# The norm chain behind attention, for rows 0 to 511 step by step inside attention's second half, for the others inside the feed-forward loops

## The edit

Both `out_projection` and the `norms` behind the two attentions, and the stage `Router`, are gone; a class `Tail` holds the chain as single steps for four chains k (two layers, two halves). Chains 0 and 2 (rows 0 to 511) are put into the attention's steps of units 8 to 15: their TensorE parts take slots of the ring of banks that the maxima use, and their norms run on DVE. Chains 1 and 3 are put into the first nine units of `Ffn0` and `Ffn1`, which start on rows 0 to 511 as soon as TensorE has issued the attention. In the second attention the router's half for rows 0 to 511 follows chain 2. `Ffn1` takes its first units in another order: expert 0 and 1 on rows 0 to 511, then both on the other rows. Many tiles move to other addresses.

```diff
+        side_at = tstart[PAIRS] + pv_lag + 4
+        ring += [(side_at + at, 3, kind, i) for at, kind, i in (RING1 if causal else RING0)]
...
+    FEATURES = 30
+    EXPONENT, ROWS, SPREAD = 34, 41, (43, 44, 45, 46)
+    RING0 = [(0, "turn", 0), (2, "product", 0), (3, "product", 1), (FEATURES, "features", 0)]
+    RING1 = RING0 + [(EXPONENT - 1, "logits", 0), (ROWS, "router rows", 0)] + [(at, "spread", i) for i, at in enumerate(SPREAD)]
...
+        def vector(self, dve, k, at, slot):
+            if 5 <= at < 9:
+                self.stat_of(dve, k, 0, at - 5)
+            if at == 9:
+                self.means(dve, k, 0)
+            if 13 <= at < 17:
+                self.scale(dve, k, at - 13)
+            if 14 <= at < 18:
+                self.add(dve, k, at - 14)
+            if 17 <= at < 21:
+                self.stat_of(dve, k, 1, at - 17)
+            if at == 21:
+                self.means(dve, k, 1)
+            if 25 <= at < 29:
+                self.normal(dve, k, at - 25)
+            if k == 2:
...
+                if at == EXPONENT:
+                    Router.logits_less_max(dve, 0, slot["logits", 0])
+                if at == EXPONENT + 2:
+                    Router.probabilities(dve, 0)
+                if at == EXPONENT + 3:
+                    Router.weights(dve, 0)
...
     class Ffn1(Stage):
...
             for k in range(NK1 + DLAG):
-                if HEAD <= k < NK1:
+                if k < NK1:
                     gate_up(pe, k)
+                if k == 0:
+                    pe.wait_ge(att1.attn_ready, 2 * PAIRS)
+                    tail1.tensor_turn(pe, 3, 2)
+                if k == 1:
+                    for i in range(2):
+                        tail1.tensor_product(pe, 3, i, 2 + i)
+                if k == FEAT1:
+                    pe.wait_ge(Tail.scaled, 16)
+                    for c in range(NC):
+                        tail1.tensor_features(pe, 3, c, 2 + c)
+                if k == GATE1:
+                    tail1.wait_slot(pe, 3, "features", 0)
+                    Router.logits(pe, 1, 2)
...
                 if k >= DLAG:
                     down(k - DLAG)
+                if k == ROWS1:
+                    Router.rows(pe, 1, 3)
+                    pe.wait_ge(s_rs, 2 * RSTEPS)
+                    for e in range(E1):
+                        if e >= 2:
+                            pe.wait_ge(s_w1d if e % 2 else s_w1a, E1 // 2 + e // 2)
+                        Router.spread(pe, 1, e, 2 + e % 2)
...
+    order = [(0, 0), (1, 0), (0, 1), (1, 1)] + [(e, hf) for e in range(2, E1) for hf in range(2)]
```

More of the change, by code:

```diff
@@ L80, in build @@
     xlo = sb("xlo", [P, NC, T], F32R, A_ + 16 * K)
-    pt = sb("pt", [P, 4, 2, HALF], F32, A_ + 8 * K)
+    pt0 = [sb(f"pt0_{i}", [P, 2, HALF], F32, G_ + 4 * K * i) for i in range(4)]
+    pt1 = [sb(f"pt1_{i}", [P, 2, HALF], F32, at) for i, at in enumerate((76 * K, 80 * K, 84 * K, 100 * K))]
     q0_t = sb("q0_t", [P, PAIRS, T], F32R, C_)
@@ L142, in build @@
     wg_sb = small("wg_sb", [P, ROUNDS, NC, 8], F32)
-    res_t = sb("res_t", [P, NC, T], F32, C_)
+    res_h = [sb(f"res_h{hf}", [P, NC, HALF], F32, at) for hf, at in enumerate((G_ + 18 * K, C_))]
     xc_t = sb("xc_t", [P, NC, T], F32, C_ + 8 * K)
@@ L171, in build @@
     wb1 = sb("wb1", [P, E1, T], F32, C_)
[L172 to L182, removed]
-                               for i, n in enumerate(("r_l", "r_e", "r_p", "r_x", "r_w")))
[L184 to L187, removed]
+    x1_h = [sb(f"x1_h{hf}", [P, NC, HALF], F32, G_ + 16 * K + 4 * K * hf) for hf in range(2)]
+    y1_t = sb("y1_t", [P, NC, T], F32, C_)
+    m_at = [68 * K + 2 * K * i for i in range(10)] + [96 * K + 2 * K * i for i in range(4)]
+    m_s, m_sw, m_ghi, m_glo = ([sb(f"{n}{i}", [P, HALF], dt, m_at[3 * j + i]) for i in range(3)]
+                               for j, (n, dt) in enumerate((("m_s", F32), ("m_sw", F32), ("m_ghi", F32R), ("m_glo", F32R))))
+    m_g = [sb(f"m_g{i}", [P, HALF], F32, m_at[12 + i]) for i in range(2)]
+    r_at = G_
+    r_l, r_e, r_p, r_x, r_w = (sb(n, [P, 4, 8], F32, r_at + 128 * i)
+                               for i, n in enumerate(("r_l", "r_e", "r_p", "r_x", "r_w")))
+    r_m, r_s = (sb(n, [P, 4], F32, r_at + 640 + 32 * i) for i, n in enumerate(("r_m", "r_s")))
+    r_gt = sb("r_gt", [P, 4, 8, 8], F32, r_at + K)
+    r_eq = sb("r_eq", [P, 4, 8, 8], F32, r_at + 2 * K)
+    wst1 = sb("wst1", [P, 4, 96], F32R, r_at + 3 * K)
+    wt1 = sb("wt1", [96, T], F32R, r_at + 5 * K)
+    rw_sb = small("rw_sb", [P, NC, 8], F32)
     PS = ctx.enter_context(nc.psum_tensor("PS", [P, 8, HALF], F32))
@@ L234, in build @@
     s_cst_b = sem("consts_ready")
+    s_rwl = sem("router_loaded")
     CONSTS, LOADED = 7, 16 * 11
@@ L653, in build, with attention @@
     stages.append(Project0)
-    def attention(tag, causal, q_t, k_t, operands, loads, v_ready, extra_pool, lead, rows_off, pv_lag):
+    def attention(tag, causal, q_t, k_t, va, pt, o_t, operands, loads, v_ready, extra_pool, lead, rows_off, pv_lag, tail, chain):
         shared = k_t.shape[1] == 2
@@ L687, in attention @@
         ring += [(out_at[u], 0, "out", u) for u in range(NU)]
+        side_at = tstart[PAIRS] + pv_lag + 4
+        ring += [(side_at + at, 3, kind, i) for at, kind, i in (RING1 if causal else RING0)]
         ring.sort()
+        side_slot = {(kind, i): 2 * (n % 2) for n, (_, _, kind, i) in enumerate(ring)}
         s_s = sem(tag + "_scores")
@@ L754, in gpsimd @@
                             extra_pool(pool, v)
+                    tail.gpsimd(pool, chain, s - side_at)
             @staticmethod
@@ L764, in slot_free @@
                             pe.wait_ge(s_nmE, i + 1)
+                        elif kind == "out":
+                            pe.wait_ge(s_at, i + 1)
                         else:
-                            pe.wait_ge(s_at, i + 1)
+                            tail.wait_slot(pe, chain, kind, i)
                 def scores(n, i):
@@ L842, in tensor @@
                             max_rows(n, i)
-                        else:
-                            out_tiles(n, i)
+                        elif kind == "out":
+                            out_tiles(n, i)
+                        else:
+                            slot_free(n)
+                            if kind == "turn":
+                                pe.wait_ge(s_at, PAIRS)
+                            tail.tensor(pe, chain, kind, i, 2 * (n % 2))
                         n += 1
@@ L891, in normalise @@
                        .then_inc(s_at, 1)
[L893 to L908, removed]
@@ L909, in attention @@
-        return Att
[L913 to L954, removed]
@@ new lines, in maximum @@
+                def maximum(n, i):
+                    u, qt, kh, w = tiles[i]
+                    dve.wait_ge(s_s, i + 1)
+                    if (i == 0 or tiles[i - 1][0] != u) and u >= 4:
+                        dve.wait_ge(s_neg, u - 3)
+                    dve.tensor_reduce(mx[:, u % 4, qt:qt + 5:4, kh], PS[:, 2 * (n % 2):2 * (n % 2) + 2, 0:w],
+                                      AX.X, ALU.max).then_inc(s_max, 1)
+                    if i + 1 == send[u]:
+                        dve.wait_ge(s_max, i + 1)
+                        if u >= 2:
+                            dve.wait_ge(s_nm, 2 * (u - 1))
+                        dve.tensor_reduce(nmd[:, u % 2, :], mx[:, u % 4, :, 0:n_kh[u]], AX.X, ALU.max, negate=True)\
+                            .then_inc(s_neg, 1)
@@ new lines, in vector @@
+                n = 0
+                for s in range(-len(tiles), NS + 6):
+                    while n < len(ring) and ring[n][0] <= s:
+                        _, _, kind, i = ring[n]
+                        if kind == "scores":
+                            maximum(n, i)
+                        elif kind == "out":
+                            normalise(n, i)
+                        elif kind != "rows":
+                            tail.evacuate(dve, chain, kind, i, 2 * (n % 2))
+                        n += 1
+                    tail.vector(dve, chain, s - side_at, side_slot)
@@ L1001, in build @@
     F0_SPLIT = 20
-    att0 = attention("att0", False, q0_t, k0_t, operands0, loads0, lambda pe: pe.wait_ge(s_vaug0, NT), split_f0, 9, 3, 2)
+    tail0 = Tail(turned_hl, lambda pe: pe.wait_ge(s_wlo, 4), bo_st, res_h)
+    att0 = attention("att0", False, q0_t, k0_t, vaug, pt0, o_t0, operands0, loads0, lambda pe: pe.wait_ge(s_vaug0, NT),
+                     split_f0, 9, 3, 2, tail0, 0)
     stages.append(att0)
[L1004 to L1008, removed]
     def stands_before(dve, step, logit, gt, eq, n):
@@ L1226, in scalar @@
                         act.wait_ge(s_sg, k - 1)
-                    act.activation(h_hi[:, k % 2, :], PS[:, k % 4, :], ACT.Identity, bias=b_up[:, k % N0:k % N0 + 1])\
+                    act.activation(h_hi[:, k % 2, :], PS[:, UPBANK[k % 4], :], ACT.Identity, bias=b_up[:, k % N0:k % N0 + 1])\
                        .then_inc(s_hhi, 1)
```

(185 more changed lines are left out.)

332 lines of the change are left out of this document (245 added, 87 removed).

## The computation

```python
x = x + ln(lora_attention(ln(x)))       # 16 heads of 16, bias, all keys
x = x + ln(moe_shared(ln(x)))           # 2 rounds: 2 shared + 6 routed experts, top 6 of 8, softmax of gates
x = x + ln(rope_gqa_attention(ln(x)))   # 16 heads of 16, 4 kv heads, causal
x = x + ln(moe_top_p(ln(x)))            # 8 experts: (silu(x@g) * (x@u)) @ d, weighted by a top-p 0.9 router
```

## Where the time went without the edit

| | kernel before |
|---|---|
| median of 3 runs | 937.79 us |
| profiled execution | 939.27 us, span 937.5 us |
| mean granted TensorE clock | 0.93 of full |
| busy PE / DVE / ACT / POOL | 828.1 / 586.6 / 467.3 / 366.0 us |

### Profiler output for the unedited kernel

One profiled execution on the slowest core, in us unless ns is written; L12 is line 12 of the kernel. 1 busy time (PEld: TensorE's weight loads), 2 busy tenths in 40 slices (PEclk: granted clock), 3 DMA queues, 4 the chain that ended last, 5 costly groups with the idle time before them and its releaser, 6 DMA issues.

```text
span 937.5 us, 13825 instructions
## 1 busy us (share of the span) xinstructions
PE 828.1 (88%) x5048; PEld 536.0 (57%) x5048; DVE 586.6 (63%) x892; ACT 467.3 (50%) x904; POOL 366.0 (39%) x452
## 2 busy tenths in 40 slices
PE   7768899999858999975689999986999999999994
PEld 5523333333457777764534434355788888888883
DVE  5677789997175777766366777626644444444444
ACT  4126778878656556543125676745423333333423
POOL 3111112441034562524434345512236556555622
PEclk9859999999979999997759999995999999999998
DMA  7886451200001000000793100000110111010001
GB/s 237 177 160 121 85 92 47 70 2 2 2 0 77 17 2 1 0 1 1 226 167 92 48 2 2 2 2 1 68 68 1 67 68 50 19 68 1 1 1 45
DMA packets 22183, 49.01 MB, mean 52 GB/s; under 512 B 5252, under 2 KB 9540, under 8 KB 20836
## 3 DMA queue, kind: packets, MB, share of 16 engines
q0 software_dynamic: 11040, 31.27, 13.3%
q1 hardware_dynamic: 10932, 16.79, 7.0%
q10 hardware_dynamic: 144, 0.07, 0.0%
HBM read 36.58 MB, written 13.63 MB: 54 GB/s over the span
## 4 chain that ended last, share of the span: by engine, by line
PE 52%; DVE 6%; ACT 5%; issue 3%; POOL 2%; DMA 1%; ACTq 0%; DVEq 0%; POOLq 0%
PE PS L543 36%; PE PS L826 4%; PE PS L808 4%; PE PS L777 2%; ACT pt L867 2%; PE PS L782 1%; DVE f_g L1314 1%; DMA q_t<-scr_q 1%; DVE stats L321 1%; ACT g_hi L1222 1%; DVE h_lo L1325 1%; PE PS L1662 1%; PE PS L796 1%; POOL rstd L335 1%; PE PS L1128 1%
## 5 line engine op out<-in xcount | busy, mean ns | idle before, releaser
L901 DVE TENSOR_REDUCE mx<-PS 128x2 f32<-128x1024 f32 (+1 forms) x224 | 247.0, 1110 | 54.1 <-PE PS L777 27.9
L867 ACT ACTIVATE pt<-PS 128x512 f32<-128x512 f32 x448 | 222.9, 549 | 91.4 <-PE PS L808 91.2
L1798 DVE TENSOR_TENSOR m_glo<-m_g,m_ghi 128x512 fp32r<-128x512 f32 x64 | 82.6, 1290 | 127.6 <-ACT m_ghi L1778 127.6
L826 PE MATMUL PS<-pt,vaug 128*32 128x256 f32 (+1 forms) x1664 | 141.7, 390 | 1.7 <-ACT o_t L876 0.7
L1814 POOL TENSOR_TENSOR m_sw<-m_s,wb 128x512 f32<-128x512 f32 x64 | 82.7, 1292 | 137.9 <-ACT m_s L1644 112.3
L777 PE MATMUL PS<-k_t,q_t 64*128 64x512 f32 (+1 forms) x448 | 100.6, 445 | 31.3 <-DMA q_t<-scr_q 22.5
L1644 ACT ACTIVATE m_s<-PS 128x512 f32<-128x512 f32 x64 | 38.3, 598 | 165.6 <-PE PS L543 165.6
L808 PE MATMUL PS<-q_t,k_t 64*128 64x512 f32 x448 | 109.4, 484 | 6.7 <-ACT pt L867 6.0
L808 PEld LDWEIGHTS PS<-q_t,k_t 64*128 64x128 f32 x448 | 43.6, 189 | 101.2 <-ACT pt L867 85.1
L543 PE MATMUL PS<-xhi,w_hi 128*128 128x512 f32 x256 | 100.6, 393 | 0.0
L543 PE MATMUL PS<-xhi,w_lo 128*128 128x512 f32 x256 | 100.3, 392 | 0.0
(11 more groups left out here) (238 smaller groups left out, 1429.9 us busy)
## 6 DMA issues: line engine op xcount, KB each, us to landing
stage<-in_w_f POOLq DMA_DIRECT2D x7, 1536.0 KB, 6.9
k_t<-scr_k POOLq DMA_DIRECT2D x6, 512.0 KB, 5.7
stage<-in_w_f POOLq DMA_DIRECT2D x6, 512.0 KB, 3.9
k_t<-scr_k POOLq DMA_DIRECT2D x8, 256.0 KB, 5.4
scr_k<-parts SPq DMA_DIRECT2D x8, 256.0 KB, 3.4
q_t<-scr_q POOLq DMA_DIRECT2D x8, 256.0 KB, 7.4
q_t<-scr_q POOLq DMA_DIRECT2D x4, 512.0 KB, 6.3
q_t<-scr_q POOLq DMA_DIRECT2D x2, 1024.0 KB, 11.0
```

The source lines that it names most:

```text
L826: m = pe.matmul(PS[32 * j:32 * j + 32, 7, lo - 256 * half:256], vaug[:, kt, w:w + 32], pt[:, s % 4, par, lo:hi], start=kt == 0, stop=s + 1 ...
L867: act.activation(pt[:, s % 4, par, q0:HALF], PS[:, 4 + (2 * s + par) % 3, q0:HALF], ACT.Exp, scale=0.25).then_inc(s_e, 1)
L901: dve.tensor_reduce(mx[:, u % 4, qt:qt + 5:4, kh], PS[:, 2 * (n % 2):2 * (n % 2) + 2, 0:w], AX.X, ALU.max).then_inc(s_max, 1)
L1798: dve.tensor_tensor(m_glo[:, k % 3, :], m_g[:, k % 2, :], m_ghi[:, k % 3, :].bitcast(F32), ALU.subtract)\
```

## On the chip

New time over old: 1.0182, so slower.

The changed kernel took 956.36 us (median of four runs, 954.66 to 958.37) against 939.49 us for the kernel before on the same chips; the ratio is 1.0182, 95% interval 1.0142 to 1.0222. The span of the traced execution grew from 937.5 to 952.9 us.

A forecast was written before the change was run, and what follows sets the result against it. TensorE was taken to bound the kernel on both sides of the gaps. Of 36 us removed at most, 17 or 18 come back (3 for each attention, 4 and 7 in the loops), 18 net: 920 us, range 909 to 934.

The forecast's parts named there:

- TensorE bounds both sides of two gaps: First attention's second half: TensorE busy 82.0 of 85 us; second feed-forward loop: busy all the time; between, mostly waiting for norms.
- the gaps go: Between attention and feed-forward loop: about 14 of 24 us go in the first layer, about 22 of 45.2 in the second.
- the router's 32 matmuls: In the second gap: they took 7.0 us, twice what was expected at full clock.
- a step of the attention has about 0.3 us of DVE to spare: In each attention, DVE takes some 12 us more in 30 to 45 of 64 steps, with about 0.3 us spare each.
- 3 us for each attention: Time given back in each attention, as DVE holds the ring that TensorE needs; the second also has half a router.
- TensorE's moved work: Transposes, projection and router matmuls from the gaps: the change removes little of this work, it moves it.
- the loops' starts give back 4 and 7 us: First feed-forward loop: norm steps between DVE's own work, about 4 us; second: router's chain of small steps and eight spreads, 7.
- The way to the other side: DVE's bursts starve the ring, attentions' clock falls, loops' starts wait: 36 us given back with 7 more, about 945; slower 0.05.

## Looking back

### Why the prediction was wrong

It forecast 920 us and a faster kernel; the changed kernel took 956.36 us and was 1.8% slower. The main cause is that the attentions have no room for the chains. Units 8 to 15 of the two attentions became 14.0 and 26.2 us longer, 40.1 us together, and with the chains and the router's half left out of the attentions the first was back at its 84.2 us, the first four of the second's units at their 11.1 us, and the kernel took 919.84 us. The second miss is that the stretches with the loops became only 24.9 us shorter.

**That TensorE bounds both sides of two gaps, and that the gaps go:** right. The first loop now starts 0.16 us behind the last output transpose, and the two stretches with the loops are 9.2 and 15.7 us shorter. Its estimate that the router's 32 matmuls, which took 7.0 us in the second gap, would take half at full clock holds too: 16 of them took 1.84 us in the second loop, at a granted clock of 1.00.

**That a step of the attention has about 0.3 us of DVE to spare, so that 3 us for each attention are enough:** wrong, and the larger of the two misses. It divided DVE's idle time between 160 and 245 us by that stretch's 64 steps. More than half of that idle time, 10.5 of 19.5 us, lies in one unit at the end, where all maxima have been taken. Two stretches of one unit in the kernel before (length, then busy time and instructions of PE, PEld, DVE, ACT, POOL, then the granted clock):

```profile
179.00:190.00 11.00, 10.89 (x101) 4.04 (x103) 10.27 (x12) 8.98 (x18) 5.50 (x9) 1.00 0.01 1
...
234.00:245.00 11.00, 9.45 (x92) 3.16 (x90) 0.50 (x2) 9.29 (x18) 0.00 (x0) 1.00 0.02 3
```

Where the chain stands, DVE is busy 10.27 of 11 us and TensorE 10.89: 0.7 us to spare a unit, not 2.4. The prediction took TensorE's moved work as neutral; its rows give about 14.6 us for it in the two attentions, an estimate at full clock (in each attention 1.0 us for eight transposes of attn, 28 matmuls of the product at 0.12 us and 1.0 us for the features' transposes, and for the router some 4 us). So the attentions should have grown by about 14.6 + 6 = 21 us, and grew by 40. The runs split this. Without the norm steps of the chains 6.6 and 5.1 us came back; without TensorE's transposes and products and their evacuations 6.6 and 10.7 us; with the router's half moved behind the last maximum 4.6 us in the second. In the first attention these are 13.2 of the 14.0 us. In the second they cannot simply be added, since 4.6 of the 10.7 us come from the unit that also holds the router.

**What the prediction missed in the second attention:** the router's half, for which the same 3 us were to do. Unit 12 took 22.4 us instead of 11.1. DVE made seven of the router's small steps there in one row, 5.6 us from 617.92 us on, while TensorE waited 4.04 us for a slot of the ring, and two of the seven took 1.60 and 2.44 us instead of 0.42, beside GpSimd instructions. Timeline of all engines in the changed kernel:

```profile
618.57 0.42 DVE L1207 TENSOR_TENSOR r_gt<-r_p 128x256 f32<-128x256 f32 x1
618.91 1.60 DVE L1208 TENSOR_TENSOR r_eq<-r_p 128x256 f32<-128x256 f32 x1
...
619.17 1.05 POOL L1822 CAST w_hi<-stage 128x1024 fp32r<-128x1024 f32 x1
...
620.31 2.40 POOL L1827 TENSOR_TENSOR w_lo<-stage,w_hi 128x1024 fp32r<-128x1024 f32 x1
620.55 2.44 DVE L1210 TENSOR_TENSOR r_eq<-r_eq,tri 128x256 f32<-128x256 f32 x1
...
624.16 0.69 PE L791 MATMUL PS<-k_t,q_t 64*128 64x384 f32 x2 [4.04 <-DVE attn L908]
```

Around this wait the granted clock was low, in a half of the attention where it was 1.00 before the change (length, then busy time and instructions of PE, PEld, DVE, ACT, POOL, then the clock):

```profile
608.00:618.00 10.00, 9.91 (x67) 5.43 (x63) 4.85 (x10) 4.72 (x10) 0.39 (x2) 0.66 0.01 2
618.00:631.00 13.00, 8.96 (x58) 3.37 (x59) 11.88 (x21) 3.38 (x11) 6.04 (x8) 0.74 0.01 1
```

What the low clock cost in the whole half can be estimated from one unit (unit 11 of the second attention) that ran with the same program at 0.82 and at 1.00, in 12.9 and 10.9 us: that is 2.0 us for the 4.6 us that it spent at the lower of the two levels (1.2 and 2.4 GHz), and the half's 107.3 us at 0.90 hold about 21 us at that level, so some 9 of the 26.2 us. How the rest of the router's share divides between its own matmuls and DVE's row was not settled.

**That the loops' starts give back 4 and 7 us:** too little. With 36 us of gap gone and the moved 14.6 us gone with it, the loops should have gained 51 - 11 = 40 us and gained 24.9. So by that estimate they gave back some 26 us and not 11; and as 14.6 of the 24.9 us are work that only moved, closing the gaps itself saved about 10. With the norm steps of the chains in the loops left out, 5.3 and 9.5 us came back, and TensorE's wait of 6.92 us for the last norm step was gone. TensorE takes the features' transposes of the other rows at unit 5 in its program order, and stood there until that step was done, so the chain's latency is still paid, only in another place. By the order of units, 6 and 7 work on rows 0 to 511 too and do not read these transposes; whether a place behind them costs less was not tried. The rest of the miss is open.

**How the two misses add up:** by these sums the attentions came out 19.5 us worse than forecast and the loops 14.7. With the loops as forecast the kernel would have been about even, with the attentions as forecast about 4 us faster; it took both to make it 1.8% slower.

**The way to the other side that the prediction named** (DVE starves the ring, the clock falls in the attentions, the loops' starts wait out the chain as before, 945 us) came true in part. DVE did hold up the ring, but the mean clock fell only in the second attention, to 0.90, and was 0.98 in the first; and the loops' starts did not wait as before, since their stretches became 24.9 us shorter. The attentions' 40.1 us are far more than it allowed for, and the time was 11 us beyond it. The chance given to a slower kernel was 5 in 100.

### What to carry to other kernels

Before work is moved into a stage to hide it, read each engine's busy time in one period of that stage at the very steps where it will stand; an average over the stage hides that the idle time sits at its end. A gap that a chain of dependent steps makes is not hidden by giving the steps to engines that the busy stage needs in order: with DVE at 10.3 and TensorE at 10.9 of 11 us a unit nearly every step came back as time, and moving steps from DVE to GpSimd, which the same maxima pass through, changed nothing. The loops' side was the part that gained. Whether it pays without the steps in the attentions is not shown: the kernel that leaves them out took 919.84 us, but it leaves some 15 us of TensorE's work undone (the estimate above). What other places in the loops leave the chain its latency was not tried.

### What the runs showed of the hardware

A DVE instruction beside a GpSimd one can last as long as it: the router's multiplication above took 2.44 us, and ended 0.28 us behind GpSimd's subtraction; the same instruction took 0.42 us in the loop. One scale step in the second attention took 2.15 us where the median is 0.40, and ended 0.15 us behind another such subtraction (timeline of the changed kernel):

```profile
573.99 2.37 POOL L1827 TENSOR_TENSOR w_lo<-stage,w_hi 128x1024 fp32r<-128x1024 f32 x1
574.36 2.15 DVE L1060 TENSOR_SCALAR work_h<-work_h,mv,rstd 128x256 f32<-128x256 f32 x1
```

The Trainium skill, "SBUF — State Buffer", section "Who interferes with whom", says that the two engines share one pair of ports as an exclusive lock, that a DVE instruction with two SBUF inputs contends with a GpSimd instruction that reads SBUF, and, of DVE's two-port modes, that the one which issues first has the pair for its whole instruction while the other blocks. These two instructions agree, as both began behind the subtraction (0.24 and 0.37 us) and ended just behind its end. The router's step of 1.60 us does not fit by its records: it ended 0.29 us behind GpSimd's cast, but began 0.26 us before it, and what held it stays open.

The Trainium skill's page "Perfetto Trace Analysis", section "Optimizing Scalar/DVE Operations", says that, as the two engines share a read port, moving work between them might not help. The run with scale, add and normal of the attentions' chains on GpSimd agrees in the outcome, with a ratio of 1.0196 after 1.0182; the waits that its trace shows there are in program order (2.91 us of TensorE, 0.34 us of DVE), and five maxima beside GpSimd's work still took 6.20 us together, so that no wait for a port shows there. A scale step took 1.23 us on GpSimd in that run, and 0.40 on DVE in the changed kernel.

The clock's price can be read from two executions of the same unit with nearly the same count of instructions on each engine, by its program the same ones: unit 11 of the second attention took 12.9 us in the changed kernel, at a granted clock of 0.82 and with TensorE busy for 12.7 us, and 10.9 us at 1.00, with 10.8 us busy, in the kernel without the norm steps in the loops, which come later and do not touch this unit. The first row is of the changed kernel, the second of that one (length, then busy time and instructions of PE, PEld, DVE, ACT, POOL, then the clock):

```profile
588.27:601.17 12.90, 12.72 (x101) 5.04 (x101) 10.17 (x20) 7.46 (x19) 5.95 (x10) 0.82 0.00 1
582.17:593.10 10.93, 10.76 (x103) 4.43 (x99) 9.94 (x20) 7.70 (x18) 6.66 (x11) 1.00 0.01 2
```
